# A graph network on one Trainium2 core: four buffers for the broadcast index rows of the first message layer, asked for one group ahead of the records

## The chip, the core and the metric

The kernel runs on one core of a Trainium2 chip. The metric is the time of one execution on the device in microseconds (us), and a kernel stands for the median of its runs. The engines are TensorE (PE, with PEld for its weight loads), VectorE (DVE), ScalarE (ACT), GpSimd (POOL) and SyncE (SP); SP does no arithmetic here, it issues most of the transfers (DMAs), which 16 DMA engines carry out.

## The reference: what is computed

There are 3125 nodes with 64 features and 100,000 edges. A first network passes messages in three steps, and a second one (three layers with four kinds of edges) follows; each is closed by a residual and a normalisation. The first network's step, cut to what matters, is this:

```python
h = node_state
for _ in range(3):
    msg_in = jnp.concatenate([h[src], h[dst], edge_attr], axis=1)
    msg = silu(msg_in @ W1e + b1e) @ W2e + b2e
    agg = jax.ops.segment_sum(msg, dst, num_segments=n) / deg
    h = h + mlp(jnp.concatenate([h, agg], axis=1), W1n, b1n, W2n, b2n)
```

The change concerns the first of the three steps, called layer 0 below (`l == 0`).

## The kernel before, in words

**Before the layers.** The edges are sorted into tiles of 128 that belong to one block of destination nodes and one pair of blocks of source nodes. Eight tiles are a group; there are NG = 160 groups, and QUADS = 40 rounds of four groups in the loops. An edge's record (its term of `edge_attr @ W1e + b1e` and four words on it) lies in device memory in `recs`. Two numbers of each edge, the source's place in its pair of blocks and the destination's place in its block, also lie there as rows of 1024 numbers per group, in `rows_d`.

**A message layer, group by group.** A gather is a matmul with a one-hot matrix. For each of the eight tiles PE multiplies three one-hot tiles (two for the source's blocks, one for the destination's block) into the table of node terms (lines 934, 935, 938). DVE adds the three parts of the found terms and the record into `z` (lines 1337 and 1341, three additions for each half of a group). ACT applies silu and POOL helps to split the result into three bf16 parts (POOL's lines 537 and 540, with ACT's line 707 between them). PE turns the destination's one-hot (line 948) and multiplies it with the parts, which sums the messages by node (line 968). ACT copies the sums out, and POOL adds them to the running sums (lines 552 to 562).

**What only layer 0 does.** The one-hot tiles are made there, and stored for the later layers, which load them from `hots_d`. To make them, SP has the two index rows of a group spread over all 128 partitions by one transfer (`load_rows`, line 435, 512 KB into a buffer of `row_in`), and DVE compares them with each partition's number (`transposed_hots`, lines 1315, 1315 and 1316) into a buffer of `ohT`. SP also loads the group's records (`load_records`, line 444, 272 KB) and stores the three finished one-hot tiles (`store_hots`, line 451, 768 KB).

**What orders it.** Each engine runs its own program in the order written, and the engines meet at semaphores; `done(g)` is the count that a semaphore has once group g is finished. SP issues, for group k, `load_rows(k)`, `load_records(k)` and `store_hots(k - 2)`, and waits in front of each: for `ohT_made` of group k - 2 (line 434, since `row_in` has two buffers), for `gat_read` and `types_made` of group k - 4, and for `ohT_made` of group k - 2 again. DVE runs `transposed_hots(g + 1)` and then `messages(g)`. The first of these waits for the rows of its group (line 1311), for the store of group g - 4's one-hot tiles out of the same `ohT` buffer (line 1312), and for PE's turning of them.

Of the kernel before, what the change touches and what calls it, by code (L numbers as in the profile page):

```python
# [5 lines left out]
ALU = mybir.AluOpType  # L6
# [3 lines left out]
BF16 = mybir.dt.bfloat16  # L10
# [4 lines left out]
P = 128  # L15
# [3 lines left out]
GT = 8  # L19
# [7 lines left out]
def gnn_kernel(nc, x, src, dst, edge_attr, edge_type, W1e, b1e, W2e, b2e, W1n, b1n, W2n, b2n,  # L27
# [14 lines left out]
    NG = -(-((E + KEYS * (P - 1)) // P + NB * (GT - 1)) // GT)  # L42
    NG += -NG % 4
    NT = NG * GT
    QUADS = NG // 4
# [19 lines left out]
    rows_by_group = rows_d.rearrange("m (g j) p -> m g (j p)", j=GT)  # L65
# [4 lines left out]
    with ExitStack() as ctx:  # L70
# [6 lines left out]
        def sem(name):  # L77
            return ctx.enter_context(nc.semaphore(name))
# [12 lines left out]
        lane = sb("lane", [P, 2])  # L91
# [39 lines left out]
        def carve(at, words, dt=F32, parts=P):  # L131
            assert at + words <= WORDS
            ap = arena[0:parts, at:at + words]
            return (ap if dt == F32 else ap.bitcast(dt)), at + words

        at = 0
        hist, at = carve(at, EC * NS, parts=NB)
        hist_v = hist.rearrange("k (e s) -> k e s", s=NS)
        meta, at = carve(at, 4 * EC, parts=EP)
        meta = meta.rearrange("p (e w) -> p e w", w=4)  # L140
        src_i, at = carve(at, EC, I32, EP)
        dst_i, at = carve(at, EC, I32, EP)
        type_i, at = carve(at, EC, I32, EP)
        part_i, at = carve(at, EC, I32, EP)
        block_b, at = carve(at, EC // 2, BF16, EP)
        span_b, at = carve(at, EC // 2, BF16, EP)
        ones_e, at = carve(at, EC // 2, BF16, EP)
        hot_d, hot_s = [], []
        for s in range(4):
            t, at = carve(at, HC * NB // 2, BF16, EP)  # L150
            hot_d.append(t.rearrange("p (e k) -> p e k", k=NB))
            t, at = carve(at, HC * NS // 2, BF16, EP)
            hot_s.append(t.rearrange("p (e k) -> p e k", k=NS))
        b_hot, at = carve(at, GT * NB // 2, BF16, EP)
        b_hot = b_hot.rearrange("p (e k) -> p e k", k=NB)
        s_hot = []
        for s in range(2):
            t, at = carve(at, GT * NS // 2, BF16, EP)
            s_hot.append(t.rearrange("p (e k) -> p e k", k=NS))
        bt_b, at = carve(at, GT * P // 2, BF16, NB)  # L160
        bt_b = bt_b.rearrange("k (j e) -> k j e", e=P)
        count_f, at = carve(at, GT * NS, F32, NB)
        count_f = count_f.rearrange("k (j s) -> k j s", s=NS)
        count_b = []
        for s in range(2):
            t, at = carve(at, GT * 3 * NS // 2, BF16, NB)
            count_b.append(t.rearrange("k (j m s) -> k j m s", m=3, s=NS))
        behind, at = carve(at, GT * P // 2, BF16, EP)
        behind = behind.rearrange("p (j e) -> p j e", e=P)
        picked, at = carve(at, GT * 3 * NS, F32, EP)  # L170
# [24 lines left out]
        at = 0  # L195
# [23 lines left out]
        for s in range(2):  # L219
            for ring in (z, msg, left):  # L220
                t, at = carve(at, GT * HID)
                ring.append(t.rearrange("p (j f) -> p j f", f=HID))
            t, at = carve(at, W3)
            msum.append(t)
        at = rings_at
        mean_t, at = carve(at, NP, F32, HID + 1)
        hidden, at = carve(at, NP, F32, HID)
# [119 lines left out]
        stored = sem("stored")  # L347

        rec_loaded = [sem(f"rec_loaded{s}") for s in range(4)]
        rows_loaded = [sem(f"rows_loaded{s}") for s in range(2)]  # L350
        hots_stored = [sem(f"hots_stored{s}") for s in range(4)]
        hots_loaded = [sem(f"hots_loaded{s}") for s in range(4)]
        ohT_made = sem("ohT_made")
# [23 lines left out]
        def done(n):  # L377

            return n + 1 + PRE
# [4 lines left out]
        def _(sp):  # L384
# [45 lines left out]
            sp.wait_ge(rows_stored, 32)  # L430

            def load_rows(k, u):
                sp.wait_ge(ohT_made, done(k - 2))
                sp.sem_inc(rows_go, 1)
                sp.dma_start(row_in[u % 2], rows_by_group[:, bass.ds(k, 1), :].rearrange("m a e -> a m e")
                             .to_broadcast([P, 2, GT * P])).then_inc(rows_loaded[u % 2], 16)

            def load_records(l, k, u):
                n = l * NG + k
# [8 lines left out]
            def store_hots(k, u):  # L448
                sp.wait_ge(ohT_made, done(k))
                sp.sem_inc(hots_go, 1)  # L450
                sp.dma_start(hots_by_group[:, bass.ds(k, 1), :].rearrange("p a w -> p (a w)"),
                             ohT[u].rearrange("p m e -> p (m e)")).then_inc(hots_stored[u], 16)
# [10 lines left out]
                             ).then_inc(hots_loaded[u], 16)  # L463


            for k in range(4):
                load_rows(k, k)
                load_records(0, k, k)
                if k >= 2:
                    store_hots(k - 2, k - 2)  # L470
            with sp.Fori(1, QUADS) as i:
                for u in range(4):
                    load_rows(4 * i + u, u)
                    load_records(0, 4 * i + u, u)
                    store_hots(4 * i + u - 2, (u + 2) % 4)
            for k in range(NG - 2, NG):
                store_hots(k, k % 4)
            for u in range(4):
# [600 lines left out]
        def _(dve):  # L1079
# [204 lines left out]
            for l in range(2 * LAYERS):  # L1284
# [19 lines left out]
                def transposed_hots(g, u, i):  # L1304

                    if isinstance(g, int):
                        dve.wait_ge(rows_loaded[u % 2], 16 * (g // 2 + 1))
                        dve.wait_ge(hots_stored[u], 16 + 16 * (g // 4))
                    else:
                        dve.wait_ge(rows_loaded[u % 2], 32 * i + 16 * (u // 2 + 1))  # L1310
                        dve.wait_ge(hots_stored[u % 4], 16 * i + 16 * (1 + u // 4))
                    dve.wait_ge(turned, done(g - 4))
                    to = ohT[u % 4]
                    for h in range(2):
                        dve.tensor_scalar(to[:, h, :], row_in[u % 2][:, 0, :], lane[:, h:h + 1], None, ALU.is_equal)
                    dve.tensor_scalar(to[:, 2, :], row_in[u % 2][:, 1, :], lane[:, 0:1], None, ALU.is_equal  # L1316
                                      ).then_inc(ohT_made, 1)

                def messages(g, u, i, l=l):
# [128 lines left out]
```

## Time and profile before

| | us |
|---|---|
| median of 3 runs | 5867.24 |
| lowest and highest | 5863.42 and 5867.33 |
| span of the profiled execution, first to last instruction | 5862.9 |
| layer 0, first rows asked for to the last group's work (1511 to 2295 in the span) | 784 |

The profiled execution shows no time beside its span; the span is 0.5 to 4.4 us below the three times. Times within the trace count from the span's start. Layer 0 is a stretch of its own: the later layers wait for its last sum, so what it gains or loses shifts everything behind it by as much.

### The profile page before, as it was taken

To read this page: it belongs to the slowest core of one execution; us is meant where nothing else is said; L and a number is where in the kernel's file an instruction comes from. 1 tells how busy PE (TensorE), PEld (TensorE's weight loads), DVE (VectorE), ACT (ScalarE), POOL (GpSimd) and SP (SyncE) were. 2 spreads that over 40 slices of the span, in tenths; PEclk is the share of its full clock that TensorE was granted. 3 is DMA by queue.
4 is the path that set the end of the run, shared out by engine and by line. 5 is a ranking of instruction groups with operands and counts; after the bars stand their busy time and mean duration, and the time that the engine had idled before them with its cause. 6 is when DMAs were issued, how large, how long until landed. Compare 5 with 4: busy or idle time off the path is not lost.

```text
span 5862.9 us, 173813 instructions
## 1 busy us (share of the span) xinstructions
PE 4725.5 (81%) x47638; PEld 4058.5 (69%) x47639; DVE 3972.5 (68%) x9658; ACT 2755.2 (47%) x4407; POOL 3395.9 (58%) x4499
## 2 busy tenths in 40 slices
PE   2666666660577777888888888899999999999998
PEld 2444444440466665777767777699998999999997
DVE  6444444440589997777767777688875888578885
ACT  1111111112456665677757777555554555455553
POOL 0777777770367775455535555366653666446663
PEclk9755555555799999999999999899998999899997
DMA  8111111117899997777757777244432444234441
GB/s 327 29 29 29 29 29 29 29 28 244 272 312 333 334 334 245 248 264 266 264 176 265 263 265 265 92 133 133 132 120 83 132 132 133 93 109 133 132 133 58
DMA packets 358467, 975.41 MB, mean 166 GB/s; under 512 B 71168, under 2 KB 83796, under 8 KB 358411
## 3 DMA queue, kind: packets, MB, share of 16 engines
q1 hardware_dynamic: 317352, 946.00, 48.9%
q0 software_dynamic: 38400, 28.13, 2.7%
q10 hardware_dynamic: 2658, 0.51, 0.0%
q8 instruction: 37, 0.61, 0.0%
q14 instruction: 20, 0.16, 0.0%
HBM read 774.54 MB, written 199.06 MB: 166 GB/s over the span
## 4 chain that ended last, share of the span: by engine, by line
PE 56%; POOL 15%; issue 10%; DMA 9%; DVE 7%; another core or an unknown queue 2%; ACT 1%; DVEq 0%; POOLq 0%; SPq 0%; ACTq 0%
PE sums L977 21%; POOL recs L517 14%; PE gat L934 10%; PE gat L935 10%; DMA arena<-rows_d 5%; PE gat L938 4%; PE sums L968 4%; DMA arena<-recs 3%; PE sums L948 2%; DMA recs<-arena 2%; DVE arena L1341 1%; PE gat L1060 1%; DVE arena L1316 1%; DVE arena L1337 1%
## 5 line engine op out<-in xcount | busy, mean ns | idle before, releaser
L934 PE MATMUL gat<-table,arena 128*128 x7680 | 1913.4, 249 | 370.8 <-DVE arena L1341 186.7
L935 PE MATMUL gat<-table,arena 128*128 x7680 | 1916.7, 250 | 0.0
L977 PE MATMUL sums<-arena 128*128 128x192 bf16 x15360 | 1887.2, 246 | 0.0
L1357 DVE TENSOR_SCALAR arena<-iota_s,meta_t 128x512 bf16<-128x512 int16 x3840 | 1523.0, 469 | 363.2 <-PE sums L977 363.2
L977 PEld LDWEIGHTS sums<-arena 128*128 128x128 bf16 x15360 | 1325.3, 98 | 0.1
L517 POOL DMA_INDIRECT recs<-arena x800 | 949.8, 1187 | 377.4 <-issue 374.9
L721 ACT CAST arena<-gat 128x768 bf16<-128x768 f32 x960 | 767.0, 799 | 809.3 <-PE gat L935 809.3
L934 PEld LDWEIGHTS gat<-table,arena 128*128 128x128 bf16 x7680 | 747.7, 97 | 548.3 <-issue 482.1
L938 PE MATMUL gat<-table,arena 128*128 x3840 | 959.9, 250 | 0.0
L540 POOL TENSOR_TENSOR arena<-arena 128x512 bf16<-128x512 f32 x480 | 532.6, 1110 | 726.3 <-ACT arena L707 726.0
L1341 DVE TENSOR_TENSOR arena<-arena,gat 128x256 f32<-128x256 f32 x1920 | 812.0, 423 | 65.8
L935 PEld LDWEIGHTS gat<-table,arena 128*128 128x128 bf16 x7680 | 748.0, 97 | 137.2 <-issue 0.4
L592 POOL TENSOR_TENSOR arena<-arena 128x256 f32<-128x256 f32 x480 | 414.5, 864 | 656.7 <-ACT arena L729 655.9
L693 ACT COPY arena<-sums 128x1024 bf16<-128x1024 bf16 x480 | 486.3, 1013 | 518.2 <-PE sums L948 517.8
L1337 DVE TENSOR_TENSOR arena<-gat,arena 128x256 f32<-128x256 f32 x960 | 402.8, 420 | 263.4 <-PE gat L938 262.1
L832 PE MATMUL gat<-arena 25*125 25x39 bf16 x800 | 232.0, 290 | 401.8 <-DVE arena L1179 401.8
L656 ACT COPY arena<-gat 25x1000 bf16<-25x1000 bf16 x100 | 98.4, 984 | 829.8 <-PE gat L806 807.8
L832 PEld LDWEIGHTS gat<-arena 25*125 25x125 bf16 x800 | 141.2, 176 | 445.9 <-DVE arena L1179 429.7
L598 POOL TENSOR_TENSOR arena<-arena 128x256 f32 x480 | 384.6, 801 | 91.2 <-POOL arena L595 91.2
L968 PE MATMUL sums<-arena 128*128 128x192 bf16 (+1 forms) x3840 | 406.1, 248 | 11.1 <-ACT arena L714 10.9
L729 ACT COPY arena<-sums 128x768 f32<-128x768 f32 x480 | 386.2, 804 | 9.9 <-PE sums L977 9.9
L938 PEld LDWEIGHTS gat<-table,arena 128*128 128x128 bf16 x3840 | 380.3, 99 | 13.4
(184 smaller groups left out, 6228.6 us busy)
## 6 DMA issues: line engine op xcount, KB each, us to landing
arena<-hots_d SPq DMA_DIRECT2D x320, 768.0 KB, 4.5
arena<-hots_d SPq DMA_DIRECT2D x480, 512.0 KB, 3.5
arena<-recs SPq DMA_DIRECT2D x640, 272.0 KB, 3.9
hots_d<-arena SPq DMA_DIRECT2D x160, 768.0 KB, 8.1
arena<-rows_d SPq DMA_DIRECT2D x160, 512.0 KB, 6.9
recs<-arena SPq DMA_DIRECT2D x1, 43520.0 KB, 119.4
recs<-arena POOLq DMA_INDIRECT x800, 2.9
arena<-in_edge_attr_dram SPq DMA_DIRECT2D x100, 62.5 KB
```

What stands on the lines that cost most here:

```text
L517: pool.indirect_dma_start(recs, bass.IndirectOffsetOnAxis(ap=addr_out[s][:, j:j + 1].bitcast(U32), axis=0), rec_out[s][:, j, :], None).the ...
L540: pool.tensor_tensor(parts[u][:, :, 2 * HID:K3], left[s], parts[u][:, :, HID:2 * HID], ALU.subtract).then_inc(low_made, 1)
L693: act.copy(oh[u], oh_ps[u % 2].rearrange("p (j n) -> p j n", n=P)).then_inc(hot_out, 1)
L721: act.copy(gb[u % 4][:, 4 * h:4 * h + 4, :], gat[:, 1024 * h:1024 * h + 1024].rearrange("p (j w) -> p j w", j=4) [:, :, 0:K3]).then_inc(ga ...
L934: pe.matmul(at, ohT[u][:, 0, tile], table_flat[:, bass.ds(off[j], K3)], start=True, stop=False)
L935: ins = pe.matmul(at, ohT[u][:, 1, tile], table_next[:, bass.ds(off[j], K3)], start=False, stop=l >= LAYERS)
L938: ins = pe.matmul(at, ohT[u][:, 2, tile], table_flat[:, bass.ds(dst_off, K3)], start=False, stop=True)
L968: ins = pe.matmul(accp[u % 2][:, 0:w], oh[u][:, j, :], parts[u][:, j, 0:w], start=j == 0, stop=j == GT - 1)
L977: ins = pe.matmul(accp[s][:, 256 * r:256 * r + K3], oh4[u][:, t, r * P:(r + 1) * P], gb[u][:, t, :], start=t == 0, stop=t == GT - 1)
L1337: dve.tensor_tensor(z[s][:, tiles, :], found_parts[:, tiles, 0:HID], rec[:, tiles, 0:HID], ALU.add).then_inc(z_step, 1)
L1341: ins = dve.tensor_tensor(z[s][:, tiles, :], z[s][:, tiles, :], found_parts[:, tiles, m * HID:(m + 1) * HID], ALU.add)
L1357: ins = dve.tensor_scalar(oh4[u][:, j, :], iota_s[:], meta_t[:, bass.ds(GT * g + j, 1), PT - HID], None, ALU.is_equal)
```

## The change

`row_in` gets two more buffers, which are carved from the arena behind the rings of layer 0 (8 KB for each partition), and `rows_loaded` two more semaphores. `load_rows(k)` waits for `ohT_made` of group k - 4 in place of k - 2. In SP's program the rows are moved one group ahead: in the place of `load_rows(k)` stands `load_rows(k + 1)`, with the records of group k and the store of group k - 2 behind it as before. The loop runs one round less, and the last four groups are written out behind it.

```diff
+        for s in range(2):
+            t, at = carve(at, GT * P, BF16)
+            row_in.append(t.rearrange("p (m e) -> p m e", m=2))
...
-        rows_loaded = [sem(f"rows_loaded{s}") for s in range(2)]
+        rows_loaded = [sem(f"rows_loaded{s}") for s in range(4)]
...
             def load_rows(k, u):
-                sp.wait_ge(ohT_made, done(k - 2))
+                sp.wait_ge(ohT_made, done(k - 4))
                 sp.sem_inc(rows_go, 1)
-                sp.dma_start(row_in[u % 2], rows_by_group[:, bass.ds(k, 1), :].rearrange("m a e -> a m e")
-                             .to_broadcast([P, 2, GT * P])).then_inc(rows_loaded[u % 2], 16)
+                sp.dma_start(row_in[u % 4], rows_by_group[:, bass.ds(k, 1), :].rearrange("m a e -> a m e")
+                             .to_broadcast([P, 2, GT * P])).then_inc(rows_loaded[u % 4], 16)
...
+            load_rows(0, 0)
             for k in range(4):
-                load_rows(k, k)
+                load_rows(k + 1, k + 1)
                 load_records(0, k, k)
                 if k >= 2:
                     store_hots(k - 2, k - 2)
-            with sp.Fori(1, QUADS) as i:
+            with sp.Fori(1, QUADS - 1) as i:
                 for u in range(4):
-                    load_rows(4 * i + u, u)
+                    load_rows(4 * i + u + 1, u + 1)
                     load_records(0, 4 * i + u, u)
                     store_hots(4 * i + u - 2, (u + 2) % 4)
+            for k in range(NG - 4, NG):
+                if k + 1 < NG:
+                    load_rows(k + 1, k + 1)
+                load_records(0, k, k % 4)
+                store_hots(k - 2, (k + 2) % 4)
...
                     if isinstance(g, int):
-                        dve.wait_ge(rows_loaded[u % 2], 16 * (g // 2 + 1))
+                        dve.wait_ge(rows_loaded[g % 4], 16 * (g // 4 + 1))
...
-                        dve.wait_ge(rows_loaded[u % 2], 32 * i + 16 * (u // 2 + 1))
+                        dve.wait_ge(rows_loaded[u % 4], 16 * i + 16 * (1 + u // 4))
...
-                        dve.tensor_scalar(to[:, h, :], row_in[u % 2][:, 0, :], lane[:, h:h + 1], None, ALU.is_equal)
-                    dve.tensor_scalar(to[:, 2, :], row_in[u % 2][:, 1, :], lane[:, 0:1], None, ALU.is_equal
+                        dve.tensor_scalar(to[:, h, :], row_in[u % 4][:, 0, :], lane[:, h:h + 1], None, ALU.is_equal)
+                    dve.tensor_scalar(to[:, 2, :], row_in[u % 4][:, 1, :], lane[:, 0:1], None, ALU.is_equal
```

SP's program at the start of layer 0, before: line 427 writes the index rows out, 435 asks for a group's rows, 444 for its records, and 451 stores one-hot tiles.

```order
L427 DMA rows_d<-arena 128x10x128
L435 DMA arena<-rows_d 128x2x1024 [waits ohT_made,meta_kept,rows_stored]
L444 DMA arena<-recs 128x544 [waits gat_read,types_made]
L435 DMA arena<-rows_d 128x2x1024 [waits ohT_made]
L444 DMA arena<-recs 128x544 [waits gat_read,types_made]
L435 DMA arena<-rows_d 128x2x1024 [waits ohT_made]
L444 DMA arena<-recs 128x544 [waits gat_read,types_made]
L451 DMA hots_d<-arena 128x3072 [waits ohT_made]
```

The same place in the changed program, whose lines stand three further on (438, 447 and 454 for 435, 444 and 451):

```order
L430 DMA rows_d<-arena 128x10x128
L438 DMA arena<-rows_d 128x2x1024 [waits ohT_made,meta_kept,rows_stored]
L438 DMA arena<-rows_d 128x2x1024 [waits ohT_made]
L447 DMA arena<-recs 128x544 [waits gat_read,types_made]
L438 DMA arena<-rows_d 128x2x1024 [waits ohT_made]
L447 DMA arena<-recs 128x544 [waits gat_read,types_made]
L438 DMA arena<-rows_d 128x2x1024 [waits ohT_made]
L447 DMA arena<-recs 128x544 [waits gat_read,types_made]
L454 DMA hots_d<-arena 128x3072 [waits ohT_made]
```

The rows of groups 0 to 3 now stand ahead of the first store, and the third and the fourth of them, whose wait is for a group before the first, have nothing left to wait for.

DVE's program where the one-hot tiles of groups 0, 1 and 2 are made, before (`rows_loaded0` and `rows_loaded1` are the semaphores of the two buffers of `row_in`):

```order
L1315 TENSOR_SCALAR arena<-arena,lane 128x1024 [waits turned,hots_stored0,rows_loaded0]
L1315 TENSOR_SCALAR arena<-arena,lane 128x1024
L1316 TENSOR_SCALAR arena<-arena,lane 128x1024
L1315 TENSOR_SCALAR arena<-arena,lane 128x1024 [waits turned,hots_stored1,rows_loaded1]
...
L1329 TENSOR_TENSOR arena<-iota_r,arena 128x8x4 [waits summed,rec_loaded0,msg_ready]
L1337 TENSOR_TENSOR arena<-gat,arena 128x256 [waits gathered]
...
L1315 TENSOR_SCALAR arena<-arena,lane 128x1024 [waits turned,hots_stored2,rows_loaded0]
```

And in the changed program, nine lines further on:

```order
L1324 TENSOR_SCALAR arena<-arena,lane 128x1024 [waits turned,hots_stored0,rows_loaded0]
L1324 TENSOR_SCALAR arena<-arena,lane 128x1024
L1325 TENSOR_SCALAR arena<-arena,lane 128x1024
L1324 TENSOR_SCALAR arena<-arena,lane 128x1024 [waits turned,hots_stored1,rows_loaded1]
...
L1338 TENSOR_TENSOR arena<-iota_r,arena 128x8x4 [waits summed,rec_loaded0,msg_ready]
L1346 TENSOR_TENSOR arena<-gat,arena 128x256 [waits gathered]
...
L1324 TENSOR_SCALAR arena<-arena,lane 128x1024 [waits turned,hots_stored2,rows_loaded2]
```

DVE's instructions and their order stay as they were. Group 2 waits for the third buffer's semaphore, where it waited for the first's second filling.

## Rows read from the trace of the kernel before

**Rows 1.** The page: the span.

```profile
span 5862.9 us, 173813 instructions
```

**Rows 2.** Busy time in two stretches of layer 0, and in part of the second.

```profile
core 0: us, PE busy (x) PEld busy (x) DVE busy (x) ACT busy (x) POOL busy (x), PEclk, DMA share, GB/s
1511.00:1765.00 254.00, 183.02 (x1896) 151.79 (x1896) 204.81 (x483) 139.93 (x234) 161.68 (x266) 0.92 0.94 306
1765.00:2295.00 530.00, 403.84 (x4457) 329.66 (x4458) 506.45 (x1112) 321.95 (x556) 382.30 (x667) 0.99 0.96 333
...
1765.00:2228.00 463.00, 353.71 (x3896) 289.07 (x3897) 442.25 (x974) 280.88 (x486) 333.38 (x583) 0.99 0.97 334
```

**Rows 3.** Waits of DVE, 1511 to 1765, then 1765 to 2295: total, times, longest.

```profile
DVE arena L1315 <- DMA arena<-rows_d: 229.0, 45, 193.0
...
DVE arena L1315 <- DMA arena<-rows_d: 4.6, 10, 1.2
```

**Rows 4.** DVE in order of time: the first rows of layer 0.

```profile
1516.65 0.88 DVE L1315 TENSOR_SCALAR arena<-arena,lane 128x1024 bf16<-128x1024 bf16 x2 [192.99 <-DMA arena<-rows_d]
```

**Rows 5.** DVE's groups by shape, 1511 to 1765, then 1765 to 2295.

```profile
L1315 DVE TENSOR_SCALAR arena<-arena,lane 128x1024 bf16<-128x1024 bf16 x98 | 54.0, 592 | 229.4 <-DMA arena<-rows_d 229.0 <-issue 0.2
L1316 DVE TENSOR_SCALAR arena<-arena,lane 128x1024 bf16<-128x1024 bf16 x49 | 26.8, 548 | 0.0
...
L1315 DVE TENSOR_SCALAR arena<-arena,lane 128x1024 bf16<-128x1024 bf16 x222 | 136.9, 658 | 7.8 <-DMA arena<-rows_d 4.6
L1316 DVE TENSOR_SCALAR arena<-arena,lane 128x1024 bf16<-128x1024 bf16 x111 | 85.8, 773 | 0.0
```

**Rows 6.** The chain that ended last, 1660 to 1700: shares, one of its pieces.

```profile
by line: DMA arena<-rows_d 84.8%; DVE arena L1316 4.9%; DVE arena L1315 4.2%; issue 4.1%; SPq L435 0.7%; DVEq L1336 0.5%; DVEq L1328 0.4%; DVEq L1340 0.3%; DVEq L1311 0.2%; SPq L434 0.2%; DVEq L1312 0.1%
...
1681.30 8.42 DMA arena<-rows_d
```

**Rows 7.** SP's issues in order of time: start, us, what.

```profile
1645.20 0.38 SPq L435 DMA_DIRECT2D arena<-rows_d  x1
1645.92 0.33 SPq L444 DMA_DIRECT2D arena<-recs  x1
1646.51 0.36 SPq L451 DMA_DIRECT2D hots_d<-arena  x1
1650.55 0.38 SPq L435 DMA_DIRECT2D arena<-rows_d  x1
```

**Rows 8.** DMA, 1540 to 1740, then 1765 to 2280 (KB, median us to landing).

```profile
q1 hardware_dynamic: 21862, 62.01, 94.6%
hots_d<-arena SPq DMA_DIRECT2D x39, 768.0 KB, 9.4
arena<-rows_d SPq DMA_DIRECT2D x39, 512.0 KB, 8.4
arena<-recs SPq DMA_DIRECT2D x39, 272.0 KB, 8.3
...
q1 hardware_dynamic: 60573, 171.95, 96.8%
arena<-rows_d SPq DMA_DIRECT2D x108, 512.0 KB, 6.7
```

**Rows 9.** Busy time again (columns as in rows 2), at the start and around 1760.

```profile
1510.00:1540.00 30.00, 16.36 (x148) 14.01 (x148) 17.19 (x43) 11.20 (x16) 6.05 (x6) 0.73 0.85 266
...
1750.00:1770.00 20.00, 14.26 (x162) 11.59 (x161) 15.68 (x39) 11.19 (x20) 14.56 (x25) 1.00 0.99 331
```

**Rows 10.** Waits of POOL, 1765 to 2228.

```profile
POOL arena L540 <- ACT arena L707: 87.0, 98, 2.7
POOL arena L552 <- issue: 26.1, 58, 0.9
POOL arena L537 <- issue: 6.4, 24, 0.3
```

## The prediction

> **What bounds the kernel now.** The span is 5862.9 us [rows 1], and the change touches layer 0 alone, so I read that stretch with the busy times by window first, then the waits of DVE, the chain, the transfers, and last POOL. The busy times show two regimes [rows 2]. From 1511 to 1765 DVE is busy 204.81 of 254 us; from 1765 to 2295 it is busy 506.45 of 530, and the transfers run at 333 GB/s against 306. A group takes one L1316, so the first regime holds 49 groups and the second 111 [rows 5]. DVE's first row operation starts at 1516.65 [rows 4]; that gives (1765 - 1516.65) / 49 = 5.07 us a group, and 530 / 111 = 4.775 us afterwards.
>
> What DVE waits for is a group's index rows, and hardly anything else [rows 3]. In the first regime it does so 45 times for 229.0 us; 193.0 of them are the wait before layer 0's first rows, which stays, so 36.0 us are left in 44 waits. In the second regime there are 10 waits of 4.6 us together. The chain says the same of the first regime: between 1660 and 1700 it lies 84.8% in the rows' transfers, one of which took 8.42 us [rows 6]. With two buffers, group k's rows are asked for when group k - 2's one-hot tiles are done, and two groups then take one transfer (8.4 us at the median [rows 8]) and the comparing of DVE.
>
> That looks like latency, which two more buffers would hide. But the transfers are nearly full at the same time: queue 1 fills 94.6% of the 16 engines between 1540 and 1740, and 96.8% later [rows 8]. Rows are asked for every 5.3 us (1645.20 and 1650.55 [rows 7]) and land 8.4 us later, so the next group's rows are in the queue before these have landed, with records and a store between them. The DMA engine that finishes a row transfer last thus always has more to do. In the first regime I read the 8.4 us as queueing for the most part.
>
> The second regime has a pace of its own. From 1765 to 2228 POOL is busy 333.38 us [rows 2] and waits 87.0 us for ACT's L707, 26.1 and 6.4 us for nothing that the profile shows [rows 10]: 452.9 of 463 us. L707 works on what POOL's L537 has just made, so POOL runs round its own chain, and DVE is 95.6% busy beside it. More buffers for rows change neither; 4.775 us a group is the floor.
>
> **The change, part by part.** *Asking earlier.* The ask for group k + 1's rows now stands behind the store of group k - 3, which has already waited for the very count that the ask wants, so it never waits. A group's rows get four groups' time to land where they had two. What this can take away at most are the waits, 36.0 + 4.6 = 40.6 us. They are not all won, as something else is late next.
>
> *What is late next at DVE.* When DVE doesn't wait, it is slower. Its busy time a group is 204.81 / 49 = 4.18 us in the first regime and 506.45 / 111 = 4.56 us in the second; L1316 takes 548 ns and then 773, L1315 592 and then 658 [rows 5]. Over 49 groups that gives back 0.38 x 49 = 18.8 us, and 36.0 - 18.8 = 17.2 us are left. By the pace it is 49 x (5.07 - 4.775) = 14.4 us; I go by the pace, which holds the gaps between the operations too. The Trainium skill has a reason for the slower operations: on the page "SBUF — State Buffer" (section "Who interferes with whom") a DVE instruction in a 2-port mode and a GpSimd instruction exclude each other for their whole length. The rows agree with it so far as the operations grow in the stretch in which POOL is busier (72% against 64% [rows 2]). Without such a lock the sum at DVE would be the whole 36.0 us.
>
> *What is late next at the transfers.* The change moves no byte less. In the first regime the engines can only fill the gaps that they have. If 94.6% becomes the 96.8% of the second regime [rows 8], 225 us (1540 to 1765) shrink by 225 x (1 - 94.6 / 96.8) = 5.1 us; at the 99% that stands between 1750 and 1770 [rows 9] it is 225 x (1 - 94.6 / 99) = 10.0 us. I take 98%, which lies between and nearer to the upper end since the ring is twice as deep: 7.8 us. At the start, 1510 to 1540, the engines are at 85% [rows 9]; filled to 94.6% these 30 us would shrink by 3.0 us, and I count 2, as the first landing itself stays where it is. Of the 4.6 us of the second regime about half is given back like that of the first (17.2 of 36.0 are kept), which leaves 2.2. **Sum: 7.8 + 2 + 2.2 = 12 us.** The lower end is 5.1 us plus nothing, the upper end 14.4 + 4.6 = 19 us, where DVE and POOL set the pace from the first group on.
>
> A page speaks against more than this. By the Trainium skill, "Perfetto Trace Analysis" (section "What "DMA-bound" means"), a kernel can be bound on the DMA engines themselves, and then large descriptors are what matters; by it alone the first regime would keep its pace and the sum be near 4 us. The same page (section "Optimization Strategy") takes a gap that repeats on a busy engine as a hint that buffers are too few, which would give the upper end. The rows stand between the two: 94.6% is neither idle nor full.
>
> *Records and stores.* The store of group k - 2 now goes out directly ahead of the rows of group k + 2, at the moment when group k - 2's tiles are done, and the records of group k + 1 follow when DVE has finished `messages(k - 3)`. Behind this wait on SP stands only the store of group k - 1, whose tiles DVE makes after those messages anyway, so nothing is held up. The records are needed more than two groups (9 us) after their ask and land in 8.3 us in the fuller regime [rows 8]; the stores have four groups (19 us) and take 9.4. Neither stands in DVE's list of waits now [rows 3], and I cost both at nothing. If the queue grew until a store took over 17 us, DVE would wait for it as it does for rows now. *The rest* is free: SP spends about 0.4 us on an issue, three in each 4.8 us, and the buffers lie in words that nothing else of layer 0 uses.
>
> **The rivals.** *DVE and POOL pace the whole layer:* 14.4 to 19 us less, 5850 us. For it speaks that the second regime carries 333 GB/s with two buffers; if the first regime is slow only because two buffers kept the engines waiting for each other, four make it like the second. Against it: its engines were already 94.6% busy while they moved fewer bytes, so their packets took longer, and the change does nothing about a packet. *Hardly anything:* the slowest engine sets the first regime and is never idle, so only the start (2 us) and half of the second regime's waits (2.2) come back: 4 us, 5863. *Slower:* the slow regime lasts longer. It ended about 1760, when the engines reached 99% and drained what was queued, while DVE waited. With four buffers more is asked for ahead, engines can drift further apart, and the queue is harder to drain; if the slow packets come from that, the regime of 5.07 us reaches into the second stretch and costs 0.295 us for each group. It decides once more than 12 / 0.295 = 41 further groups are slow; with all 111 the loss is 33 us less the start's 2, which gives about 5898. Against it: in the second regime DVE waited for rows 10 times, once 1.2 us, and the slow regime didn't come back. *That the change doesn't do what it says* I exclude: the asks are ahead in SP's program, and their wait is always met.
>
> **How the numbers follow.** The three runs lie within 4 us of each other, so 0.2% (11.7 us) is about what can be told from no change. I give the partly won wait (12 us, from 5 to 14) a chance of 0.38, the full pace of DVE and POOL 0.24, hardly anything 0.20, and slower 0.18. The profiled span is 4.3 us below the median of the runs; the saving is taken from the median: 5867.2 - 12 = 5855 us. Half of the first case lies beyond 11.7 us: faster 0.24 + 0.19 = 0.43, same 0.19 + 0.20 = 0.39, slower 0.18. The range goes from 5845 (19 us won, and 3 for the unknown of the start) to 5880, which takes in the first three cases and the third of the slow one in which some 85 groups at most are slow; what lies outside has about 2 in 10. The likeliest case alone reaches from 5853 to 5862.
>
> **What would show it.** Right: DVE's waits for rows in layer 0 behind the first one fall from 40.6 us to under 25; the first 49 groups take 4.8 to 4.95 us each; L1315 and L1316 grow there towards 658 and 773 ns; the share of the DMA engines between 1540 and 1740 rises above 0.96, with 320 GB/s or more; the second regime stays at 4.7 to 4.8 us. Wrong: the share rises and the bytes per us do not, so that the packets have only become longer; the regime of 5 us reaches beyond 1800; or DVE's list of waits shows a store or records in place of the rows. Layer 0 is over about 12 us sooner, and all behind it keeps its length.

## The result and the profile after

| | before | after |
|---|---|---|
| median of the runs | 5867.28 us (4 runs) | 5830.63 us (4 runs) |
| lowest to highest | 5863.42 to 5870.51 | 5826.71 to 5832.75 |
| ratio, 95% interval | | 0.9943 [0.9929, 0.9957] |
| span of the profiled execution | 5862.9 us | 5828.7 us |

The kernel became 36.7 us faster; 12 us were forecast, and 5830.6 us lies below the range of 5845 to 5880. TensorE's mean granted clock differs between the two profiled executions (0.86 before, 0.96 after), but a later run of the same kernel with a clock of 0.86 took 5829.74 us, so the gain doesn't come from there.

All of it is in layer 0. By the trace, the third comparison of group 0 ends at 1517.9 us before and at 1520.5 after, that of group 50 at 1772.1 and 1751.8, and the last one at 2291.9 and 2257.2. So the first 50 groups took 5.08 us each and now take 4.63, which is 22.9 us; the 109 behind them took 4.77 and now take 4.64, which is 14.4 us; group 0's third comparison ends 2.6 us later. The sum is 34.7 us, and the span is 34.2 us shorter.

Line numbers of DVE and POOL are 9 higher after the change: L1315 is L1324, L1316 is L1325, L537 is L546, L540 is L549. The busy times of layer 0 (columns as in [rows 2]):

```profile
1514.00:1765.00 251.00, 189.34 (x2080) 152.65 (x2081) 234.80 (x525) 155.10 (x256) 174.08 (x290) 0.98 0.98 345
1765.00:2260.00 495.00, 384.00 (x4272) 309.12 (x4269) 477.46 (x1070) 320.04 (x535) 379.37 (x643) 1.00 0.96 339
```

There is one pace now, not two. DVE's waits for rows between 1514 and 1765 are left with the first landing (193.0 us) and one more of 2.5 us; behind 1765 there is none:

```profile
DVE arena L1324 <- DMA arena<-rows_d: 195.5, 2, 193.0
```

DVE's comparisons in the same two stretches, to be held against [rows 5]:

```profile
L1324 DVE TENSOR_SCALAR arena<-arena,lane 128x1024 bf16<-128x1024 bf16 x108 | 82.9, 808 | 196.9 <-DMA arena<-rows_d 195.5
L1325 DVE TENSOR_SCALAR arena<-arena,lane 128x1024 bf16<-128x1024 bf16 x53 | 28.9, 546 | 0.0
...
L1324 DVE TENSOR_SCALAR arena<-arena,lane 128x1024 bf16<-128x1024 bf16 x213 | 168.6, 831 | 2.9
L1325 DVE TENSOR_SCALAR arena<-arena,lane 128x1024 bf16<-128x1024 bf16 x107 | 57.6, 538 | 0.0
```

The long operation has changed its place: L1316 took 773 ns in the second stretch, and now the third comparison is at 538 and the first is long. L1324 holds the first and the second: between 1765 and 2140 their medians are 1.07 and 0.54 us. In all DVE is busy 477.46 / 107 = 4.46 us a group where it was 506.45 / 111 = 4.56. The transfers between 1540 and 1740, beside [rows 8]:

```profile
q1 hardware_dynamic: 24307, 69.03, 99.1%
...
hots_d<-arena SPq DMA_DIRECT2D x43, 768.0 KB, 7.9
arena<-rows_d SPq DMA_DIRECT2D x43, 512.0 KB, 9.2
arena<-recs SPq DMA_DIRECT2D x43, 272.0 KB, 8.0
```

They moved 69.03 MB where they moved 62.01, with the engines busy 99.1% instead of 94.6%: 11% more bytes in 5% more busy time. A row transfer takes 9.2 us instead of 8.4, and behind the first landing DVE waits for one only once.

### The profile page after: what moved, and what is told of

Read it like the earlier page. It is cut to its first block, busy times and chain, and to the rows that moved or that the text cites. A ratio compares the mean times of both kernels' runs of the same rounds, so it can differ in the third digit from the quotient of the medians.

```text
span 5828.7 us, 173701 instructions
## 1 busy us (share of the span) xinstructions
PE 4717.0 (81%) x47638; PEld 4041.8 (69%) x47639; DVE 3973.2 (68%) x9658; ACT 2768.2 (47%) x4407; POOL 3418.3 (59%) x4499
## 4 chain that ended last, share of the span: by engine, by line
PE 56%; POOL 22%; issue 10%; DMA 4%; another core or an unknown queue 2%; ACT 2%; DVE 2%; POOLq 2%; SPq 0%; ACTq 0%; DVEq 0%
PE sums L986 21%; POOL recs L526 15%; PE gat L943 11%; PE gat L944 10%; PE gat L947 4%; PE sums L977 4%; POOL arena L546 3%; DMA arena<-recs 3%; PE sums L957 2%; ACT arena L716 2%; POOL arena L549 2%; PE gat L1069 1%; DMA recs<-arena 1%; POOL arena L561 1%
## 5 line engine op out<-in xcount | busy, mean ns | idle before, releaser
L943 PEld LDWEIGHTS gat<-table,arena 128*128 128x128 bf16 x7680 | 744.3, 97 | 528.4 <-issue 458.6
L549 POOL TENSOR_TENSOR arena<-arena 128x512 bf16<-128x512 f32 x480 | 522.5, 1089 | 697.0 <-ACT arena L716 696.7
L944 PEld LDWEIGHTS gat<-table,arena 128*128 128x128 bf16 x7680 | 744.5, 97 | 139.8 <-issue 0.5
L1324 DVE TENSOR_SCALAR arena<-arena,lane 128x1024 bf16<-128x1024 bf16 x320 | 250.2, 822 | 199.7 <-DMA arena<-rows_d 195.5
```

The lines of the kernel that those rows point to most:

```text
L549: pool.tensor_tensor(parts[u][:, :, 2 * HID:K3], left[s], parts[u][:, :, HID:2 * HID], ALU.subtract).then_inc(low_made, 1)
L943: pe.matmul(at, ohT[u][:, 0, tile], table_flat[:, bass.ds(off[j], K3)], start=True, stop=False)
L944: ins = pe.matmul(at, ohT[u][:, 1, tile], table_next[:, bass.ds(off[j], K3)], start=False, stop=l >= LAYERS)
```

## The experiments

The runs were made in several sets, each beside its own runs of the kernel before (medians 5855 to 5865 us), so ratios are compared rather than times. A period is the time from one group's third comparison to the next one's, from the trace. Each diff shows the core of its edit.

**Which half of the change does it.** Four buffers with the ask left in its old place, and the earlier ask with two buffers (the first edit is made to the kernel after, the second to the kernel before):

```diff
-                    load_rows(4 * i + u + 1, u + 1)
+                    load_rows(4 * i + u, u)
```

```diff
-                    load_rows(4 * i + u, u)
+                    load_rows(4 * i + u + 1, u + 1)
```

> Four buffers, but the rows of group k asked for in their old place, ahead of the records of group k: asked three groups ahead of their use, where the changed kernel has four and the kernel before two. Theory A (what counts is how early rows land): in the changed kernel rows land 9 to 10 us before DVE takes them, so a group (4.6 us) less still leaves 4 to 5 us, and nearly the whole gain stands: 5826 to 5838 us. Theory B (what counts is the order of the issues, rows behind a store and records on their own, which shortens the packets): most of the gain goes, 5845 to 5868 us.

> Two buffers as before, but the ask for group k + 1's rows ahead of group k's records, waiting for the one-hot tiles of group k - 1: rows are asked for no earlier than before, and the records and the store behind them a group later. Theory A: no gain, 5860 to 5900 us. Theory B (order of the issues): a gain of 10 us or more, under 5857 us.

e1 took 0.9944 [0.993, 0.9959] of the time of before, with a period of 4.63 us from the first group to the last. e2 took 0.9999 [0.999, 1.0008], with (means of ten groups) 4.71 us in the first ten, 5.05 to 5.19 us up to group 50 and 4.63 to 4.87 behind it. The buffers are the whole gain and the order of the issues is worth nothing. The kernel after, run again beside later kernels, gave 0.9953 [0.9937, 0.9969]:

> The changed kernel as it is, for comparison on this chip: 0.993 to 0.9957 of the time of the kernel before.

**Whether POOL's own chain is the floor.** POOL's addition of the counts (L559 before, L568 after) is left out; the counts are then missing in the sums.

```diff
-                    if l == 0:
-                        at = macc[:, bass.ds(to + HID, R)]
-                        pool.tensor_tensor(at, at, part[:, K3:W3], ALU.add)
```

> The changed kernel without POOL's addition of the edge counts in layer 0 (4 columns, 0.33 us a group by the trace, so the counts and all that is divided by them are left out). Theory A (POOL's chain now sets layer 0's pace at 4.63 us): layer 0 gets 0.15 to 0.35 us a group shorter, 25 to 55 us: 5776 to 5806 us. If DVE or the transfers set the pace: 5825 to 5835 us.

> The same addition left out of the kernel before. If POOL's own chain was the floor of 4.775 us in its second regime, as the prediction had it, the 111 groups of that regime get 0.15 to 0.35 us shorter: 5830 to 5851 us. Theory A (the two-buffer loop from the one-hot tiles to the next but one rows held both regimes): almost nothing, 5858 to 5870 us.

The kernel after without it took 0.9935 [0.9922, 0.9948], a period of 4.62 us from 1765 on, 0.02 us less and far less than expected. The kernel before without it took 1.0003 [0.9994, 1.0012], with both stretches nearly as they were (5.04 and 4.75 us). The operation took 335 ns in the kernel after and 221 in the kernel before, but in both a wait of 0.19 us came up in its place. The rows are from 1765 to 2140 us: the kernel after without the operation (L568 is its last addition), then the kernel before with it and without it (L559 is then the last addition).

```profile
POOL arena L568 <- POOL arena L564: 15.4, 81, 0.2
...
L559 POOL TENSOR_TENSOR arena<-arena 128x4 f32 x79 | 17.4, 221 | 0.0
...
POOL arena L559 <- POOL arena L555: 14.8, 78, 0.2
```

From the start of the first small addition to the end of the last one it takes 1.46 us instead of 1.51 in the kernel after, and 1.34 instead of 1.31 in the kernel before. So e4 didn't shorten POOL's chain, and can't tell whether that chain was the floor of the second stretch. e1 tells: POOL's program is that of the kernel before there, and the pace is 4.63 us, so 4.775 was not POOL's floor.

**What belongs to the first 50 groups.** The kernel before with a pause of 40 small memsets on DVE behind the fourth group, with the one-hot tensor 64 groups further in device memory, and with the index rows 64 groups further (one run each):

```diff
+                    for r in range(40):
+                        step(dve.memset(v[:], 0.0))
```

```diff
-    hots_d = nc.dram_tensor("hots_d", [NG, P, 3 * GT * P], BF16, kind="Internal").ap()
+    hots_d = nc.dram_tensor("hots_d", [NG + 64, P, 3 * GT * P], BF16, kind="Internal").ap()[64:NG + 64]
```

```diff
-    rows_d = nc.dram_tensor("rows_d", [2, NT, P], BF16, kind="Internal").ap()
+    rows_d = nc.dram_tensor("rows_d", [2, NT + 512, P], BF16, kind="Internal").ap()[:, 512:512 + NT]
```

A fourth kernel (e15, one run as well) has the rows 32 groups further, with 256 in place of 512.

> The kernel before, with 40 memsets of an unused tile on DVE behind the fourth group, a pause of some tens of us in which all transfers land. Theory C (the slow first regime keeps itself up: transfers queue, and engines run apart): after the pause the regime doesn't come back, and all later groups take 4.75 to 4.8 us. Theory D (the transfers of the first groups are slow in themselves, by place or number): about 5.1 us a group again until group 50. Theory E (slow by the time since the start): the regime ends at about 1765 us, some 8 to 12 groups earlier than without the pause.

> The kernel before, with the stored one-hot tiles 64 groups (48 MB) further on in device memory, all else the same. If the first regime comes from where the first 50 groups' stores lie (theory D, stores): no slow regime, 4.75 to 4.8 us from the first group. Otherwise it ends at group 50 as before.

> The kernel before, with the index rows 64 groups further on within a longer tensor in device memory. If the first regime comes from where the first 50 groups' index rows lie (theory D, rows): no slow regime, or one of another length. Otherwise it ends at group 50 as before.

> The kernel before with the index rows 32 groups (256 tiles, 65 KB) further into their tensor, where 64 groups took the slow first stretch away. Place theory (the rows of the first 50 groups lie in a slow place of device memory): the slow stretch of 5.0 to 5.2 us ends at about group 18 instead of 50, 8 to 11 us less than before. Rival (what ends it is a count of groups or of packets, and 64 groups helped by another chance): it ends at group 50 again, no change.

With the pause (5929.0 us) the slow stretch began later and still ended at group 50: 5.02 to 5.13 us a group before, 4.60 to 4.92 behind. So neither the time nor a start that is too close sets its end. With the one-hot tensor moved nothing changed (5858.45 us, end at group 50). With the rows moved by 64 groups the slow stretch was gone (5844.69 us; 4.54 to 4.88 us a group up to group 100, though 5.0 behind group 140). With the rows moved by 32 it was gone as well (5847.75 us; 4.62 to 4.85 us up to group 50) and did not end at group 18: the expectation of one fixed slow place in memory is refuted. What the trace shows is the mean length of the rows' 2048-byte packets between 1600 and 1700 us: 134 ns in the kernel before, 107 and 104 ns with the rows moved, and 110 ns in the kernel after, whose rows lie where they lay. The median is 84 ns in all of them, so a few long packets make the difference. With two buffers the place of the rows thus counts; what makes the packets long is open. Two buffers alone don't explain it, as e9 and e10 below have four and the rows in the old place, and 122 ns in the same stretch. DVE's waits of the kernel with rows moved by 64, 1540 to 1740 us, where the kernel before has 27.6 us in 36:

```profile
DVE arena L1315 <- DMA arena<-rows_d: 11.9, 20, 1.2
```

**Whether the transfers were full.** The kernel after with every group's records loaded a second time into a spare buffer in layer 0, 272 KB more a group:

```diff
+                    sp.dma_start(spare[u],
+                                 recs_by_group[:, bass.ds(k, 1), :].rearrange("p a w -> p (a w)")
+                                 ).then_inc(spare_loaded[u], 16)
```

> The changed kernel with the records of each group loaded a second time in layer 0, into a spare buffer (272 KB more to 1552 KB a group). If a share of 0.97 of the DMA engines means that they are full, a group takes 4.63 x 0.97 x 1824 / 1552 = 5.28 us, about 100 us more in all. If the share counts packets that only wait, and there is room: 4.63 to 4.75 us a group, 0 to 20 us more than the changed kernel, with shorter packets or a share near 1.

0.9974 [0.9962, 0.9985] of before: 17% more bytes cost 0.003 of the time against the kernel after, a period of 4.74 for 4.63 us. Between 1765 and 2140 us (columns as in [rows 2]):

```profile
1765.00:2140.00 375.00, 279.54 (x3144) 227.47 (x3144) 360.49 (x786) 224.54 (x391) 282.01 (x473) 1.00 1.02 391
```

391 GB/s at a share of 1.02, where the kernel after has 343 at 0.97. A share of 95% or 97% was not full. It counts the time that packets take, and that isn't fixed by their size: the rows' packets took 85 ns on average here between 1600 and 1700 us, and 110 in the kernel after.

**What holds the kernel after at 4.63 us.** In 74 of its 81 groups between 1765 and 2140 us DVE's first comparison starts while POOL's second subtraction runs, and ends 0.28 us behind it. One such group, first DVE (two comparisons in one row) and then POOL:

```profile
1953.62 1.75 DVE L1324 TENSOR_SCALAR arena<-arena,lane 128x1024 bf16<-128x1024 bf16 x2
...
1953.54 1.08 POOL L549 TENSOR_TENSOR arena<-arena 128x512 bf16<-128x512 f32 x1 [0.84 <-ACT arena L716]
1954.58 0.50 POOL L561 TENSOR_TENSOR arena<-arena 128x64 f32<-128x64 f32 x1
```

Two kernels lighten one side of this: POOL's L549 on 8 of 64 columns, or DVE's third comparison on 128 of 1024 columns, from group 4 on, counted from 0 (the other columns are left as they are).

```diff
-                    pool.tensor_tensor(parts[u][:, :, 2 * HID:K3], left[s], parts[u][:, :, HID:2 * HID], ALU.subtract
+                    w = 8 if l == 0 and not (isinstance(g, int) and g < 4) else HID
+                    pool.tensor_tensor(parts[u][:, :, 2 * HID:2 * HID + w], left[s][:, :, 0:w], parts[u][:, :, HID:HID + w], ALU.subtract
```

```diff
-                    dve.tensor_scalar(to[:, 2, :], row_in[u % 4][:, 1, :], lane[:, 0:1], None, ALU.is_equal
+                    w = GT * P if isinstance(g, int) and g < 4 else P
+                    dve.tensor_scalar(to[:, 2, 0:w], row_in[u % 4][:, 1, 0:w], lane[:, 0:1], None, ALU.is_equal
```

> The changed kernel with POOL's second large operation of layer 0 on 8 of 64 columns (the low part of the messages is left out for the rest): about 0.8 us a group less on POOL. If POOL's chain sets the 4.63 us: 4.0 to 4.4 us a group, 35 us or more off the changed kernel, and DVE's first comparison is no longer stretched. If DVE sets it by its own work: 4.55 to 4.63 us, 0 to 13 us off.

> The changed kernel with DVE's third comparison of layer 0 on 128 of 1024 columns from the fifth group on (seven of eight destination one-hot tiles are stale): about 0.4 us a group less on DVE. If POOL's chain sets the 4.63 us: unchanged within 5 us, and DVE's first comparison is stretched longer by what the third one saves. If DVE's own work sets it: 4.2 to 4.4 us, 35 us or more off.

Both became slower than the kernel before: 1.0064 [1.0048, 1.0081] and 1.0094 [1.0077, 1.0111], with periods of 5.09 and 5.20 us. No expectation allowed for that. In e9 DVE has its short comparisons and then waits for PE's gather (L948 there is the gather's last matmul), 1765 to 2140 us:

```profile
DVE arena L1349 <- PE gat L948: 80.3, 66, 2.9
```

PE in turn has a register load ahead of each gather (nine values of `places`, the table offsets of a group's tiles), which the busy times leave out. The rows of that line give its shortest, median and longest time in ns. In the kernels before, after and e9, between 1765 and 2140 us:

```profile
L916 PEldq TENSOR_LOAD <-places x79: 838/1251/2375, 1767.9 to 2137.7; - x79
```

```profile
L925 PEldq TENSOR_LOAD <-places x81: 837/846/1163, 1765.4 to 2136.0; - x81
```

```profile
L926 PEldq TENSOR_LOAD <-places x73: 839/1958/3109, 1765.8 to 2136.9; - x73
```

So the load is a suspect in all the slow cases. It was cut to one value from group 4 on, in the kernels after (e12), before (e13) and e9 (e14); the gather then keeps the blocks of the first groups.

```diff
+                        if l == 0 and not (isinstance(g, int) and g < 4):
+                            pe.load([dst_reg[u % 2]], places[0:1, bass.ds(ROW * g + GT, 1)])
```

> The kernel after, with PE's register load of layer 0 cut from nine values to one from the fourth group on (the source blocks are then those of the first groups, so the gather reads wrong blocks). Theory P (a register load that lies too long ahead of the gather cost the second stretch of before; in the kernel after it is done about 1.1 us ahead of the gather, which waits for DVE's last addition L1350): no change against the kernel after, ratio to before 0.9945 to 0.9965, period 4.62 to 4.66. Rival A (only the rows decide, the load is never in the way): the same. Rival L (the load is part of the path in the kernel after as well): 0.2 to 0.5 us a group less, ratio 0.980 to 0.990.

> The kernel before with the same short register load. Theory P: the second stretch (from group 50) falls from 4.77 to 4.60 to 4.66 us a group, as after, and the first keeps most of its 5.07, since DVE waits for rows there: 13 to 20 us less, ratio 0.9965 to 0.998. Rival A (two buffers of rows hold the second stretch up by themselves): no change, ratio 0.999 to 1.001, second stretch 4.72 to 4.80.

> The kernel with the subtraction L549 on 8 of 64 columns, which was slower by 67 us than the kernel after, with the short register load as well. Theory P (its register load of 1.77 us on average, ending last ahead of the gather in half of the groups, made it slow): the period falls from 5.15 to 4.1 to 4.5 us, 5735 to 5800 us, ratio 0.979 to 0.990. Rival (the lightened POOL upsets the step of DVE and POOL, whatever PE loads): ratio 1.004 to 1.008, period 5.0 to 5.2.

e12: 0.9947 [0.9933, 0.996], period 4.63, so the load is not on the path of the kernel after. e14: 0.9787 [0.9772, 0.9802], period 4.05: it was what made e9 slow, and with both taken away layer 0 runs 0.58 us a group faster than after. For e10, whose load took 1.9 us on average, this was not tried. DVE's comparison is at 512 ns there, for 831 in the kernel after:

```profile
L1330 DVE TENSOR_SCALAR arena<-arena,lane 128x1024 bf16<-128x1024 bf16 x186 | 87.5, 512 | 4.7 <-DMA arena<-rows_d 1.6
```

e13 is the telling one: 0.9999 [0.999, 1.0008], 4.73 us a group behind group 50, so my guess that the load had cost the second stretch was wrong. Its DVE got faster and then waited for rows. First the kernel before, then e13, 1765 to 2140 us, the busy times and DVE's waits:

```profile
1765.00:2140.00 375.00, 285.12 (x3161) 232.43 (x3161) 358.61 (x789) 227.90 (x393) 270.96 (x474) 0.99 0.97 335
...
DVE arena L1315 <- DMA arena<-rows_d: 2.8, 6, 1.0
```

```profile
1765.00:2140.00 375.00, 288.17 (x3176) 235.27 (x3175) 338.99 (x792) 235.09 (x397) 284.84 (x474) 0.99 0.97 335
...
DVE arena L1318 <- DMA arena<-rows_d: 24.2, 49, 1.0
```

DVE is busy 19.6 us less, waits for rows 21.4 us more, and makes as many groups. The loop of the two row buffers (ask, transfer, compare, ask) had a period of 4.7 to 4.8 us of its own in the second stretch too. It showed as hardly any wait because DVE's own operations were stretched to nearly the same length.

**Why the register load grows, and a version that keeps the whole computation.** POOL's second subtraction is put behind the four small additions of another group, where POOL waited 0.84 us ahead of it (e16, nothing left out), and the same with the short register load (e17):

```diff
-                        low_part(4 * i + u - 1, (u + 3) % 4)
-                        add_sums(4 * i + u - 4, u, i)
+                            low_part(4 * i + u - 1, (u + 3) % 4, second=False)
+                            add_sums(4 * i + u - 4, u, i)
+                            low_part(4 * i + u - 1, (u + 3) % 4, first=False)
```

> The kernel after, nothing left out: in layer 0 POOL makes the second subtraction (L549) of a group behind the four small additions of another group, where it stood ahead of them and POOL waited 0.84 us for ScalarE's copy. Theory S (the step of POOL and DVE sets 4.63 us: POOL's wait and the stretch of DVE's first comparison under L549): the period falls to 4.2 to 4.55 us, 5760 to 5820 us, ratio 0.983 to 0.9935. Rival P (PE's register load comes into the way as soon as DVE is faster, as with the lightened kernels): 4.65 to 5.2 us, 5835 to 5905 us, ratio 0.996 to 1.008.

> The same order on POOL with PE's short register load (the source blocks stay those of the first groups). Theory S, whether the load is in the way or not: 4.05 to 4.5 us a group, 5740 to 5810 us, ratio 0.979 to 0.992. Rival (the order on POOL is not what holds 4.63 us): 4.6 to 4.7 us, ratio 0.993 to 0.997.

e16 is slower than the kernel before, 1.0059 [1.0045, 1.0073], period 5.00, as the rival of its expectation had it; e17 is faster than after, 0.9877 [0.9862, 0.9892], period 4.40. The register load is again the difference. In e16 its long cases fall, by the trace, on the time when the 6144-byte packets of the one-hot store fill the engines: in 53 of the 55 loads over 1.1 us between 1765 and 2140, more than 8 of the 16 engines are at such packets on average. These packets read SBUF, while those of rows and records write it. The last kernel (e18, one run) is e16 with that store cut to a third and the records loaded twice more in its place; the later layers then read the stored third in place of the rest, so only layer 0 is compared:

```diff
-                sp.dma_start(hots_by_group[:, bass.ds(k, 1), :].rearrange("p a w -> p (a w)"),
-                             ohT[u].rearrange("p m e -> p (m e)")).then_inc(hots_stored[u], 16)
+                sp.dma_start(hots_by_group[:, bass.ds(k, 1), 0:GT * P].rearrange("p a w -> p (a w)"),
+                             ohT[u][:, 0, :]).then_inc(hots_stored[u], 16)
+                for s in range(2):
+                    sp.dma_start(spare[u % 2][s], recs_by_group[:, bass.ds(k, 1), :].rearrange("p a w -> p (a w)")
+                                 ).then_inc(spare_loaded[u % 2], 16)
```

> The kernel with POOL's second subtraction behind its small additions (5.11 us a group, register load 1.75 us on average between 1765 and 2240 us), its one-hot store in layer 0 cut to the first of three 2048-byte parts, and the group's records loaded twice more instead, into a spare buffer: 2.0 KB out of SBUF and 4.3 KB more into it for each partition, 6.4 KB where 6.1 KB stood. Later layers read that first part three times, so they and the output differ, and only layer 0 is read. Theory S (the packets that read SBUF for the store hold the register load up): the load falls to 0.85 to 1.2 us on average and the period to 4.2 to 4.6 us. Rival D (any traffic that fills the DMA engines holds it up): the load stays at 1.5 to 1.9 us and the period at 4.9 to 5.3 us.

Its period is 4.41 us from group 50 on, that of e17, at 372 GB/s. The load, first in e16 and then in e18:

```profile
L932 PEldq TENSOR_LOAD <-places x74: 837/1734/2973, 1764.0 to 2136.4; - x74
```

```profile
L947 PEldq TENSOR_LOAD <-places x85: 837/847/869, 1767.9 to 2137.6; - x85
```

More traffic than in e16 (311 GB/s) and a load that is never held up: it is the big store that lengthens it there. Whether it does so by reading SBUF or by its longer packets isn't separated, as the cut changes both. Nor does the store lengthen every load: the kernel after has the same store and a median of 846 ns, and there no load meets more than 8 engines at it. In the kernel before, the longer loads (1251 ns at the median) mostly fall outside these packets (41 of 58 over 1.1 us), and e13 shows that they cost nothing; what lengthens them is not settled. No version that computes everything beat the kernel after (e1 is its equal); a version that moves the register load out of the store's way was not found.

## Why the prediction missed

*Right in kind.* The waits for rows were what the buffers could take away, and they are gone: 2.5 us are left of the 40.6 that the prediction asked to fall under 25. The engines' share rose over 0.96 and the bytes over 320 GB/s. The paces that it named missed in both stretches: 4.63 us where 4.8 to 4.95 stood, and 4.64 where 4.7 to 4.8 stood. Records and stores cost nothing, and what lies behind layer 0 kept its length. Taking the buffers alone and the order alone (e1, e2) bears out that the loop of two buffers was the bound.

*The step that failed first: "More buffers for rows change neither; 4.775 us a group is the floor."* The second stretch gave 14.4 us, where the sum had 2.2. POOL's waits and busy time filled 452.9 of 463 us [rows 10], and I took a full sum for a chain that nothing else drives. That sum holds waits for ACT and waits for nothing that the profile shows, and it can't tell who sets the pace. e1 gave the loop of rows more buffers, left POOL's program as it was, and the pace fell to 4.63 us. The list of waits showed 4.6 us for rows, and I took this as all that rows could cost. e13 shows the opposite: as soon as DVE is faster, 24.2 us of row waits stand there at the same pace. Two loops of nearly equal length hide each other; the sum of the waits is then no bound on the gain.

*The term for the transfers was too small.* "In the first regime the engines can only fill the gaps that they have" gave 7.8 us, and 2 for the first 30 us. Nearly all of both lies in the first 50 groups, which gave 22.9 us: this is the larger miss, 13.1 us beside 12.2 in the second stretch. (That group 0 ends 2.6 us later can't be put down to the change: the same point lies between 1511.0 and 1520.5 us over all the runs, and at 1514.3 in e1.) The failed step is that the 8.4 us of a row transfer were taken "as queueing for the most part", with the share of 94.6% read as nearly full. They were time that two more buffers could hide: in the kernel after a transfer takes 9.2 us and DVE waits for one only once. e8 moves 391 GB/s through the same engines, and in the kernel after the rows' packets themselves became shorter, 110 ns for 134, with which the prediction didn't reckon ("the change does nothing about a packet").

*The give-back at DVE was too large.* The slower operations came as foreseen, but at other places: L1324 went from 592 to 808 ns and L1325 stayed at 546. For the first stretch it is 234.80 / 53 - 4.18 = 0.25 us a group instead of 0.38, and for the second DVE even became 0.10 us faster. With these sizes the prediction's own sum at DVE comes near the result: 36.0 - 49 x 0.25 = 24 us for the first stretch, and 4.6 + 109 x 0.10 = 15.5 for the second, where 22.9 and 14.4 were measured. On the lock between DVE and POOL the trace agrees with the Trainium skill's page "SBUF — State Buffer" (section "Who interferes with whom") so far as the first of DVE's two comparisons ends 0.28 us behind POOL's L549 in 74 of 81 groups, and as they take 512 ns where L549 is small (e14). The step that failed is the one from the lock to a fixed price: the two operations met in another way once the rows were in time.

*The rules weighed.* The hint that a repeating gap on a busy engine can mean too few buffers (the Trainium skill, "Perfetto Trace Analysis", section "Optimization Strategy") is what e1 bore out. The reading by a bound on the DMA engines (the Trainium skill, the same page, section "What "DMA-bound" means"), by which the prediction had 4 us, was not borne out: the same engines moved 391 GB/s in e8. The rival nearest to the result, DVE and POOL pacing the whole layer (5850 us), had the mechanism for the first stretch and the same wrong floor of 4.775.

## What to carry to other kernels

Take a list of waits as the lower end of what a loop costs: if the waiting engine's own operations are stretched by a neighbour, the loop may be as long as they are without showing as a wait; ask of each buffer ring how long one turn takes (ask, transfer, use) and hold that against the period. A share of busy DMA engines says nothing of room that is left; load something more, as e8 did, and see whether the bytes per us rise. And before lightening an engine that sets the pace, look for what is done only just ahead of need, here a register load that the busy times leave out: three lighter or better ordered kernels (e9, e10, e16) were slower by 60 us or more than the one that they were made from.

## What the hardware showed that was not expected

- A register load of nine values from SBUF by PE's sequencer takes 0.84 us in a quiet stretch (836 to 867 ns for 100 of them between 2400 and 2800 us of the kernel before) and one value 0.30 us at best (e12). In e16, where it mostly falls on the one-hot store's 6144-byte packets, nine values take up to 3.0 us; in e18, with that store cut to a third and more loads into SBUF, 372 GB/s in all, 0.87 at most.
- The 16 DMA engines moved 343 GB/s at a share of 0.97 in the kernel after, and 391 GB/s at 1.02 in the same program with more to load (e8).
- Between 1600 and 1700 us the rows' 2048-byte packets took 134 ns on average, or 104 and 107 with the tensor moved, with two buffers in use, and 110 ns at the old place with four (122 in e9 and e10).
